# Six more groups of the last-node counts built and counted ahead of the scatter loop

## The diff under test

One count group instead of two is made and counted in each iteration of the scatter loop. The six others move ahead of it. Four new buffers (`homes`) hold one-hots: two in the weights of the first three blocks, one in `PR`, one in `ring`. Groups 0 and 1 are now made before VectorE waits for the router's product, groups 2 to 7 after `take_own`, groups 8 and 9 after the second scan; TensorE counts 0 to 7 where it counted 0 to 3, and 8 and 9 between the gather loop and the scatter loop. Groups 10 to 15 stay in the loop and use one buffer instead of two.

```diff
--- before.py
+++ after.py
@@ -54,6 +54,7 @@
 PASSES = 1 + -(-EC // SLOTS)
 PASS_STEPS = 17
 GRP = 2
+GN_LOOPS = SLOTS // GRP // 4
 
 ALU = mybir.AluOpType
 ACT = mybir.ActivationFunctionType
@@ -229,9 +230,12 @@
         digit_hi = picked[:, 2 * CAND:2 * CAND + CAND // 2].bitcast(BF16)
         digit_lo = picked[:, 2 * CAND + CAND // 2:3 * CAND].bitcast(BF16)
         half = HG * (NHI + NLO) // 2
-        homes = [words[:, 0:half], words[:, half:2 * half], words[:, 2 * half:3 * half], Gw[:, 3 * EC - half:3 * EC]]
+        dead = W_all[:, COLS["tok_Wq"][0]:GROUP_COLS[2][1]]
+        homes = [words[:, 0:half], words[:, half:2 * half], words[:, 2 * half:3 * half], Gw[:, 3 * EC - half:3 * EC],
+                 dead[:, 0:half], dead[:, half:2 * half], PRw[:, 0:half], ring[:, :, :].rearrange("p a n -> p (a n)")[:, 0:half]]
+        HELD = len(homes)
         COUNTS = CAND // HG
-        EARLY = COUNTS - SLOTS // 4
+        EARLY = COUNTS - GN_LOOPS
         oh_hi = [h[:, 0:HG * NHI // 2].bitcast(BF16).rearrange("p (u v t) -> p u v t", v=NHI, t=2) for h in homes]
         oh_lo = [h[:, HG * NHI // 2:half].bitcast(BF16).rearrange("p (u v t) -> p u v t", v=NLO, t=2) for h in homes]
         hi_pairs = digit_hi.rearrange("p (u t) -> p u t", t=2)
@@ -953,7 +957,9 @@
             def onehots(i, home):
 
                 if not isinstance(i, int) or i >= EARLY:
-                    dve.wait_ge(counted, i - 1)
+                    dve.wait_ge(counted, i)
+                elif i >= HELD:
+                    dve.wait_ge(counted, i - HELD + 1)
                 at = bass.ts(i, HG // 2)
                 for pairs, width, onehot in ((hi_pairs, NHI, oh_hi[home]), (lo_pairs, NLO, oh_lo[home])):
                     shape = [P, HG // 2, width, 2]
@@ -1223,6 +1229,8 @@
 
             layernorm(flat(H), flat(X), 5, arrive=after_silu)
             edge_digits()
+            for i in range(2):
+                onehots(i, i)
             dve.wait_ge(router_ready, 1)
             lv = LG[:, :, :].rearrange("p k (b e) -> p (k b) e", b=B)
             for c in range(NCH):
@@ -1235,7 +1243,7 @@
             dve.wait_ge(keys_ready, 1)
             best_of_segments()
             take_own()
-            for i in range(EARLY):
+            for i in range(2, HELD):
                 onehots(i, i)
 
 
@@ -1248,6 +1256,8 @@
             edge_fields(0)
             dve.wait_ge(force_ready, 4 * NCH)
             scan(1)
+            for i in range(HELD, EARLY):
+                onehots(i, i - HELD)
             dve.wait_ge(residual_ready, 5)
 
             def after_scan(c):
@@ -1346,8 +1356,8 @@
                     for h in range(2):
                         for s in range(0 if reg else 1, 2):
                             spread_out(4 * r + (2 * h + s), 2 * h + s, first=first)
-                        if not reg:
-                            onehots(2 * r + (EARLY + h), h)
+                        if not reg and h == 0:
+                            onehots(r + EARLY, 0)
 
                 four_groups(0, first=not reg)
                 with dve.Fori(1, GN // 4) as r:
@@ -1766,7 +1776,7 @@
             turn_rest(0)
 
             MM(ps[:, 4, 0:2 * NHI], zeros[:, :], zeros[:, 0:2 * NHI], start=True, stop=False, skip_group_check=True)
-            for i in range(EARLY):
+            for i in range(HELD):
                 count(i, i)
             pe.wait_ge(scan_ready, 4)
             pe.wait_ge(coef_ready, 4)
@@ -1822,6 +1832,9 @@
                 spread(GN - 1, 1)
                 gather(GN - 2, 0)
                 gather(GN - 1, 1)
+                if fresh:
+                    for i in range(HELD, EARLY):
+                        count(i, i - HELD)
 
                 def scatter(g, u, half_g=None):
                     if fresh and u % 2 == 0:
@@ -1838,8 +1851,8 @@
                     for h in range(2):
                         for s in range(2):
                             scatter(4 * r + (2 * h + s), 2 * h + s, 2 * r + h)
-                        if fresh:
-                            count(2 * r + (EARLY + h), h)
+                        if fresh and h == 0:
+                            count(r + EARLY, 0)
 
             def join_counts():
```

## What the kernel has to compute

```python
h = (x_flat @ W_gat).reshape(M, HEADS, NUM_EXPERTS)        # M = 2304 nodes
a_src = (h * att_src).sum(-1); a_dst = (h * att_dst).sum(-1)
e = leaky_relu(a_src[src] + a_dst[dst], negative_slope=0.2)
ee = exp(e - segment_max(e, dst)[dst])
denom = segment_sum(ee, dst)
msg = h[src] * (ee / (denom[dst] + 1e-16))[:, :, None]
agg = segment_sum(msg, dst)
```

## Where the time went without the edit

| | before |
|---|---|
| median of 3 runs (lowest to highest) | 624.03 us (623.24 to 625.5) |
| the profiled execution, its span | 625.97 us, 624.2 us |
| PE busy (TensorE matmul) | 387.9 us, 62% |
| DVE busy (VectorE) | 429.3 us, 69% |
| ACT busy (ScalarE) | 261.9 us, 42% |
| POOL busy (GpSimd) | 79.2 us, 13% |
| mean granted TensorE clock | 0.782 |

### Its profile

One profiled execution on the slowest core, in us unless ns is written; L12 is line 12 of the kernel. 1 busy time (PEld: TensorE's weight loads), 2 busy tenths in 40 slices (PEclk: granted clock), 3 DMA queues, 4 the chain that ended last, 5 costly groups with the idle time before them and its releaser, 6 DMA issues.

```text
span 624.2 us, 7209 instructions
## 1 busy us (share of the span) xinstructions
PE 387.9 (62%) x2295; PEld 218.0 (35%) x2296; DVE 429.3 (69%) x1075; ACT 261.9 (42%) x546; POOL 79.2 (13%) x54
## 2 busy tenths in 40 slices
PE   5896625939030216966045883996368678756997
PEld 2223424423020215324044662554132345544332
DVE  0888986988989967979974698995846455542000
ACT  2002223746740042543011885771555356742554
POOL 0000450310010020003000464551000000000000
PEclk9998555858655575987565897799679799975999
DMA  9900000000000000000000000000000000000001
GB/s 338 420 2 0 1 0 0 2 1 0 0 2 0 0 1 0 1 1 2 0 0 0 2 0 0 0 0 2 2 0 2 0 1 1 1 1 2 0 14 25
DMA packets 7343, 12.83 MB, mean 21 GB/s; under 512 B 4112, under 2 KB 4112, under 8 KB 6928
## 3 DMA queue, kind: packets, MB, share of 16 engines
q1 hardware_dynamic: 7312, 12.45, 5.4%
HBM read 11.84 MB, written 0.59 MB: 20 GB/s over the span
## 4 chain that ended last, share of the span: by engine, by line
PE 35%; DVE 21%; issue 9%; ACT 5%; POOL 3%; POOLq 0%; DVEq 0%; ACTq 0%
PE ps L1561 5%; PE ps L1833 4%; PE ps L1579 4%; DVE SA L1177 4%; POOL G L435 3%; DVE SA L1178 3%; PE ps L1539 2%; DVE SA L1180 2%; PE ps L1947 2%; PE ps L1744 2%; PE ps L1987 1%; PE ps L1735 1%; PE ps L1976 1%; DVE st L789 1%; PE ps L1896 1%
## 5 line engine op out<-in xcount | busy, mean ns | idle before, releaser
L511 ACT ACTIVATE G<-ps,weights_sb 128x384 f32<-128x384 f32 x96 | 50.2, 577 | 39.5 <-PE ps L1564 31.0
L1539 PE MATMUL ps<-weights_sb,X 128*128 128x128 f32 x63 | 15.1, 425 | 65.8 <-DVE X L809 65.8
L1561 PE MATMUL ps<-XF,weights_sb 64*128 64x384 f32 x192 | 47.2, 575 | 0.3 <-DVE st L1132 0.3
L479 ACT ACTIVATE T<-XC 128x384 f32<-128x384 f32 x27 | 14.0, 521 | 73.7 <-DVE XC L790 73.5
L1744 PE MATMUL ps<-weights_sb,SA 128*128 128x128 f32 x54 | 11.6, 371 | 53.2 <-DVE SA L1180 53.2
L1579 PE MATMUL ps<-G,weights_sb 128*64 128x384 f32 x192 | 42.3, 519 | 1.7 <-ACT G L511 1.6
L1833 PE MATMUL ps<-G 128*128 128x360 f32 x96 | 35.0, 508 | 10.8 <-POOL G L447 10.7
L1527 DVE TENSOR_TENSOR H<-ps,H 128x384 f32<-128x384 f32 x3 | 1.7, 558 | 50.6 <-PE ps L1586 50.6
L1539 PEld LDWEIGHTS ps<-weights_sb,X 128*128 128x128 f32 x63 | 12.5, 224 | 67.2 <-issue 44.3
L960 DVE TENSOR_TENSOR gam<-gam,digit_values 128x864 bf16<-128x864 bf16 (+1 forms) x30 | 32.8, 1137 | 0.0
L1807 PE MATMUL ps<-parts,ring 128*128 128x72 bf16 (+1 forms) x288 | 28.3, 251 | 4.4 <-ACT ring L651 4.0
(11 more groups left out here) (412 smaller groups left out, 977.3 us busy)
## 6 DMA issues: line engine op xcount, KB each, us to landing
gam<-gammaT SPq DMA_DIRECT2D x2, 2048.0 KB, 13.6
G<-edges SPq DMA_DIRECT2D x2, 1024.0 KB, 12.3
weights_sb<-weights SPq DMA_DIRECT2D x1, 1385.0 KB, 15.8
weights_sb<-weights SPq DMA_DIRECT2D x1, 955.5 KB, 13.2
weights_sb<-weights SPq DMA_DIRECT2D x1, 900.0 KB, 12.0
weights_sb<-weights SPq DMA_DIRECT2D x1, 867.0 KB, 12.2
out<-H SPq DMA_DIRECT2D x6, 96.0 KB, 1.8
XF<-xT SPq DMA_DIRECT2D x1, 512.0 KB, 4.5
```

The source lines that it names most:

```text
L511: nc.scalar.activation(held_hidden(n, b), hidden_bank(n, b), func, bias=bias[:, j:j + 1]).then_inc(g_ready[m], 1)
L1539: last = nc.tensor.transpose(ps[:, c, j * P:(j + 1) * P], blk(src, BC * c + j), ident)
L1561: last = MM(hidden_bank(n, b), w(w1, own[b])[:, j * P:(j + 1) * P], XF[own[b], at], start=True, stop=gate is None)
```

## Measured

Run time went down by 1.1%.

The changed kernel took 617.65 us (median of 4 runs, 616.61 to 618.9), the kernel before 624.76 us beside it (median of 4, 623.24 to 626.31). The ratio is 0.9887, with a 95% interval of 0.9854 to 0.9920. Its profiled execution has a span of 616.2 us, 8.0 us under the 624.2 us of before. The profiled execution of before (625.97 us) was itself one of the longer ones, 1.9 us above the median of 624.09 us that this kernel had beside the experiments, so differences between the traces are not the timed differences.

The account below looks back on a forecast made before the run. The prediction took the scatter loop to be bound by TensorE's own order of work, with VectorE sometimes late. From 624.0 us it took 6.0 us for counts and late one-hots, added 0.3 us, giving 618.3 us, range 616.0 to 621.5 us.

Parts of the forecast that it names:

- What sets the loop: Scatter loop: TensorE's own order of work sets it, 2.89 us a half; VectorE comes late now and then.
- TensorE's counts, 6 x 0.6 = 3.6 us: Scatter loop: six of twelve counts leave, shortening TensorE's path by about 3.6 us.
- a seam: Scatter loop: some 0.05 us added to each count's 0.55 us of matmuls.
- Late one-hots, 2.5 us of the 4.0 us of waits: Scatter loop: VectorE loses six pairs at 1.47 us, so 2.5 us of TensorE's 4.0 us of waits go.
- The allowance for ScalarE as the next limit: Scatter loop: ScalarE's one-hots come close behind, so only 2.5 us of the 4.0 us was taken.
- The moved work is hidden: Ahead of the loop: added one-hots lie in VectorE's idle times of 3.59, 3.09 and 2.55 us, almost free.
- The 0.3 us kept back for the expert layer: Expert layer: two more pairs behind the own keys delay its sums; some 0.3 us may remain.
- The way to the other side, 627 us: VectorE's path: six added pairs not hidden, 8.8 us more against 6 us saved, 627 us; no separate chance given.

## Looking back

### Why the prediction was right on the time, and where it went wrong

The forecast was 618.3 us, in a range of 616.0 to 621.5 us; measured were 617.65 us, 7.1 us less than the kernel before beside it. The main cause of the gain: the scatter loop got 6.3 us shorter (35.55 to 29.25 us in the two traces). The loop goes in eleven halves, each eight scatter matmuls with or without a count behind them. VectorE, busy for 98% of the first ten, had made TensorE late by 3.5 us in all; it lost half of its one-hots there, and these waits went. TensorE, which then set the pace, lost half of its counts, another 2.8 us.

- **What sets the loop.** The prediction said: TensorE's own order, with VectorE late now and then, and it added the two gains up. The lateness was as said, three of ten halves, but the adding up failed. With six counts cut from TensorE alone (down to one matmul each) and all one-hots kept, the loop took 34.25 us, 1.3 us less than before where 2.2 us should have come, and the kernel was no faster (625.35 against 624.09 us). With six pairs of one-hots cut from VectorE alone and all counts kept, the loop took 32.05 us, 3.5 us less. The two alone make 4.8 us, together they make 6.3 us. Some 0.6 us of the difference is the one matmul left in each cut count (a half of 2.53 instead of 2.42 us); about 0.9 us of TensorE's relief comes only once VectorE has room. VectorE had none: its work alone (0.90 us a spread, 1.47 us a pair) would fit into a half of 2.89 us, but beside GpSimd's spreads a pair took up to 2.7 us and a spread 2.1 us, so ten spreads and ten pairs, 23.7 us by themselves, filled 31.8 of 32.3 us.
- **TensorE's counts, 6 x 0.6 = 3.6 us.** Too large. Two halves went from 5.78 to 5.31 us, 0.47 us for each count, 2.8 us for six. The 0.55 us of a count are not all the engine's time, since its end overlaps the start of the next scatter: before, a count began at 405.14 us and the next scatter at 405.52 us. The prediction added a seam where the row has an overlap.
- **Late one-hots, 2.5 us of the 4.0 us of waits.** Too small. The ten halves from 396.86 to 429.25 us of before took 32.4 us, against 28.9 us at 2.89 us each; all of these 3.5 us went. They hold late spreads too, which the 4.0 us leave out (another 1.1 us of waits of TensorE's weight load). The allowance for ScalarE as the next limit was not needed: after, TensorE's matmuls run back to back (5.08 us of them in each 5.31 us and the count behind), and no matmul there waits for ScalarE. That the two mis-sized terms cancel almost to nothing, 6.1 against 6.3 us, is luck.
- **The moved work is hidden.** Right. Ahead of the router's product 2.87 us of one-hots left 0.63 us of an idle time of 3.59 us, behind the second scan 2.86 us left 0.32 of 3.09 us, and the two extra pairs ahead of the expert layer took its 2.55 us of idle time down to 0.51 us. With the six groups neither made nor counted anywhere the kernel took 617.93 us, the same. The 0.3 us kept back for the expert layer did not appear.
- **The way to the other side, 627 us** with all 8.8 us of added one-hots exposed, fell with the same run.
- **Outside the sum.** The forecast gain was 5.7 us, the timed one 7.1 us. In the traces 0.8 us of the gain stand behind the first input transfers, before any of the changed work, and about 0.5 us between the loop and the next stage. No term of the prediction covers them, and no run here shows a cause.

A pair of one-hots or a spread of VectorE that fell beside one of GpSimd's spreads took up to 1.2 us longer (1.47 to 2.68 us, 0.90 to 2.11 us), close to the 1.4 us that such a GpSimd spread takes by itself. The Trainium skill, in "SBUF — State Buffer", section "Who interferes with whom", says that a VectorE instruction with both inputs in SBUF contends with a GpSimd instruction that reads SBUF, and that the port pair which they share is locked by one of them at a time. The traces agree with that: a pair that began at 408.06 us, with a GpSimd spread running until 409.41 us, ended at 410.74 us, 1.33 us behind that spread, where an undisturbed pair takes 1.47 us.

### What to carry to other kernels

Where two engines hand work to each other in a loop, the waits of one don't tell what relief of it is worth: take the busy time of both in the loop's window, without its last pass, and relieve the fuller one first. Here VectorE had 98% and TensorE 93%, with VectorE counted at its durations beside GpSimd; at its undisturbed ones, 23.7 of 32.3 us, it would have looked the emptier one. Over the whole loop, with the last wait for the counts in it, the two shares are 92% and 93% and don't tell. Work moved out of such a loop is free where the engine waits anyway; three idle times of 2.5 to 3.6 us took 8.8 us of one-hots, once each was matched by what follows it and not by its length alone. And try both halves of such a move by themselves: here the relief of TensorE alone brought the loop 1.3 us and the kernel nothing.

### What the runs showed of the hardware

A gain in one stage could be lost in another that was not touched. With six counts cut out of the scatter loop the loop was 1.3 us shorter in the trace, yet the 188.2 us behind it, the same instructions as before, took 1.8 us more, at a granted TensorE clock of 0.82 where it had been 0.85 and 0.95. Its timeline at the end of the graph block's expert layer, eight output matmuls:

```profile
481.98 2.83 PE L1896 MATMUL ps<-G,weights_sb 128*64 128x384 f32 x8
```

The kernel before was through the same eight in 2.05 us (483.61 to 485.66 us of its span), in two fours of 0.87 us. The granted clock has two levels, 1.2 and 2.4 GHz, and its mean in a stretch says how much of it passed at either. Each kernel has one trace here, so it isn't shown that the cut counts caused this. What moved the clock is open: in the 16.2 us ahead of the layer it was even higher with the counts cut, 0.71 against 0.61, with TensorE busy for 4.67 and 5.22 us. The changed kernel had 0.85 and 0.95, like the kernel before.

The Trainium skill, in "TensorE: Matmul & The Clock Gate", section "What's actually happening", describes a clock that passes all or half of the pulses by how busy TensorE has been. The rows here give only means: 1.00 in the loop, 0.61 to 0.95 in the stretches behind it that are named here, which fit a mix of the two levels. Which past work sets the level in this layer no run here shows.
